# Normalising and transposing each image chunk once and repeating it by DMA, in an attention and convolution kernel

### What does this kernel compute?

```python
def reference(x, qkv_w, proj_w, proj_b, weight_coord, radius, weights):
    x = x + attention(group_norm(x), qkv_w, proj_w, proj_b)
    # make_kernels: kernels[c] = sum over 4 points p of weights[c, p] * tent[p]   (11x11)
    kernels = make_kernels(weight_coord, radius, weights)
    x = x + conv2d(group_norm(x), kernels[:, None], padding=5, feature_group_count=384)
    return x
```

### Which lines change?

A chunk is normalised once by ScalarE (scale and shift of the group norm alone, without the point's weight), transposed once (one 128x128 block), and copied from PSUM to SBUF. SyncE then writes it to a DRAM buffer and reads it back four times in one transfer (a repeating read), so that each point has its copy on 32 partitions. GpSimd multiplies the 128x512 tile by the weights of (point, channel), and four matmuls follow as before. A partition now is a (point, row, x) triple. `scale`, `turn` and the transfers run several chunks ahead of the convolution. The list `DIRECT` of a second way (repeating by ScalarE) is empty. Of image 0's chunks, 15 instead of 20 are woven beside the attention; one group list of the softmax denominators has one group more, and some places of the schedule are shifted.

```diff
-DEN_GROUPS = [..., (2, 2, 4), (2, 2, 2, 2), (2, 2, 4), (8,)]
+DEN_GROUPS = [..., (2, 2, 4), (2, 2, 2, 2), (2, 2, 2, 2), (8,)]
-Z_RING = 3
-Z_ON_ACT = ((0, 0, 1), (0, 0, 0))
+Z_RING = 4
+SPREAD_RING = 6
 ZW_RING = 4
-POOL_POINTS = 2
+DIRECT = ()
+TURN_AHEAD = 7
+IN_AHEAD = 5
+WEIGH_AHEAD = 1
+SCALED_RING = 4
+TURNED_RING = 6
+Z_ON_ACT = ((0, 0, 1), (0, 0, 1))
...
-CONV_FROM = 82.5
-CONV_BESIDE = 20
-CONV_LAST = 21
-CONV_NORM = 22
+CONV_FROM = 85.5
+CONV_BESIDE = 15
+LEADS = (4.7, 3.7, 2.2, 1.7)
+CONV_LAST = 16
+CONV_FIRST = 17
+CONV_NORM = 18
...
     def turned(b, c):
-        return [("turn", b, c), ("turn_out", b, c)]
+        ...
+        return [("turn", b, c), ("turn_out", b, c), ("z_out", b, c)]
...
     order.append(("load_y", 1))
-    for c in range(CONV_BESIDE, CONV_LAST):
-        order += conv(0, c)
-    for i in range(CT * QC):
+    order += conv_to(CONV_FIRST, 1)
+    for i in range(CT):
         order += project(1, i)
-    for c in range(CONV_LAST, CONV_NORM):
-        order += conv(0, c)
-    order += norm_y(1) + weigh_first(1)
-    for c in range(CONV_NORM, CHUNKS):
-        order += conv(0, c)
-    for c in range(CHUNKS):
-        order += conv(1, c)
+    order += conv_to(CONV_LAST, 1)
+    for i in range(CT, CT * QC):
+        order += project(1, i)
+    order += conv_to(CONV_NORM, 1)
+    first, rest = norm_y(1)[:2], norm_y(1)[2:]
+    order += first + conv_to(CONV_NORM + 1, 1) + rest + conv_to(CONV_NORM + 2, 1) + conv_to(CHUNKS * BATCHES, 2)
...
+            def z_out(b, c):
+                sp.wait_ge(turned_ready[z_on_act(b, c)], z_count(b, c))
+                n = moved_count(b, c) % TURNED_RING
+                sp.dma_start(z_rows[CHUNKS * b + c].rearrange("q (h c) -> (q h) c", c=P), turned_z[n]).then_inc(z_written[n], 16)
+
+            def z_in(b, c):
+                n = moved_count(b, c)
+                sp.wait_ge(z_written[n % TURNED_RING], 16 * (n // TURNED_RING + 1))
+                if n >= SPREAD_RING:
+                    sp.wait_ge(z_weighed, n - SPREAD_RING + 1)
+                sp.dma_start(spread_z[n % SPREAD_RING],
+                             z_rows[CHUNKS * b + c].unsqueeze(0).to_broadcast([POINTS, P // POINTS, QN])).then_inc(z_landed[n % SPREAD_RING], 16)
...
             def turn_chunk(b, c):
...
-                for at in range(ACROSS):
-                    mm = pe.transpose(ps[:, at * P:(at + 1) * P], blocks[:, at], ident_s[:])
+                    pe.wait_ge(scaled_ready, n + 1)
+                    mm = pe.transpose(ps[:, 0:P], rows, ident_s[:])
...
-            def weigh(b, c):
-                wait_weigh(act, b, c)
-                for p in range(POOL_POINTS, POINTS):
-                    rows, zw_p, scale, shift_p = weighed(b, c, p)
-                    act.activation(zw_p, rows, ACT.Identity, bias=shift_p, scale=scale).then_inc(act_weighed, 1)
+            def scale_chunk(b, c):
+                ...
+                act.activation(scaled[n % SCALED_RING].rearrange(form, h=ACROSS, x=BLOCK_X), chunk_rows(b, c), ACT.Identity,
+                               bias=shift[1][:, 0:1], scale=rstd[1][:, 0:1]).then_inc(scaled_ready, 1)
...
             def weigh(b, c):
-                wait_weigh(pool, b, c)
-                pool.tensor_tensor(pool_carrier[:, c:c + 1], halfpow[:], halfpow[:], ALU.add)
-                for p in range(POOL_POINTS):
-                    rows, zw_p, scale, shift_p = weighed(b, c, p)
-                    pool.tensor_scalar(zw_p, rows, scale, shift_p, ALU.mult, ALU.add).then_inc(pool_weighed, 1)
+                n = moved_count(b, c)
+                if n == 0:
+                    pool.wait_ge(convw_loaded, 16)
+                pool.wait_ge(z_landed[n % SPREAD_RING], 16 * (n // SPREAD_RING + 1))
+                if CHUNKS * b + c >= Z_RING:
+                    pool.wait_ge(conv_full, CHUNKS * b + c - Z_RING + 1)
+                part = spread_z[n % SPREAD_RING].rearrange("q (h c) -> q h c", c=P)
+                pool.tensor_tensor(z[(CHUNKS * b + c) % Z_RING], part, convw_s[:, c // CHUNKS_CT].unsqueeze(1).to_broadcast([P, ACROSS, P]),
+                                   ALU.mult).then_inc(z_weighed, 1)
...
             def turn_out(b, c):
...
-                dve.tensor_copy(z[:, c % Z_RING], side[BANK["turn", b, c]][:].rearrange("q (h c) -> q h c", c=P)).then_inc(z_ready[0], 1)
+                dve.wait_ge(turned, turn_place(b, c) + 1)
+                if n >= TURNED_RING:
+                    dve.wait_ge(z_written[n % TURNED_RING], 16 * (n // TURNED_RING))
+                dve.tensor_copy(turned_z[n % TURNED_RING], side[BANK["turn", b, c]][:, 0:P]).then_inc(turned_ready[0], 1)
```

More of the change, by code:

```diff
@@ L36 @@
 ADD_HEADS = 2
-DEN_GROUPS = [(8,), (4, 2, 2), (4, 4), (4, 2, 2), (8,), (8,), (4, 4), (4, 4), (2, 2, 4), (2, 2, 2, 2), (2, 2, 4), (8,)]
+DEN_GROUPS = [(8,), (4, 2, 2), (4, 4), (4, 2, 2), (8,), (8,), (4, 4), (4, 4), (2, 2, 4), (2, 2, 2, 2), (2, 2, 2, 2), (8,)]
 MAX_UNITS = HG * KT
@@ L49 @@
 CHUNKS_CT = IMG // CHUNK_ROWS
-Z_RING = 3
-Z_ON_ACT = ((0, 0, 1), (0, 0, 0))
+Z_RING = 4
+SPREAD_RING = 6
 ZW_RING = 4
-POOL_POINTS = 2
+DIRECT = ()
+DIRECT_AHEAD = 3
+COPIES = 3
+TURN_AHEAD = 7
[4 more added lines that the diff above has]
+Z_ON_ACT = ((0, 0, 1), (0, 0, 1))
 ACROSS = 4
@@ L87, in window_of, with direct, turn_place, moved_count @@
     return next(w for w, window in enumerate(WINDOWS) if row in window[2])
+def direct(b, c):
+    return b == BATCHES - 1 and c in DIRECT
+def turn_place(b, c):
+    order = sorted(range(CHUNKS), key=lambda n: (n - (DIRECT_AHEAD if direct(b, n) else TURN_AHEAD), n))
+    return CHUNKS * b + order.index(c)
+def moved_count(b, c):
+    return sum(not direct(n // CHUNKS, n % CHUNKS) for n in range(CHUNKS * b + c))
+def direct_count(b, c):
+    return sum(direct(n // CHUNKS, n % CHUNKS) for n in range(CHUNKS * b + c))
 def z_on_act(b, c):
@@ L95, in z_count @@
 def z_count(b, c):
-    return sum(z_on_act(b, c) == z_on_act(n // CHUNKS, n % CHUNKS) for n in range(CHUNKS * b + c + 1))
+    return sum(z_on_act(b, c) == z_on_act(n // CHUNKS, n % CHUNKS) and not direct(n // CHUNKS, n % CHUNKS)
+               for n in range(CHUNKS * b + c + 1))
 def window_bank(b, ct, w):
@@ L107, in window_count, with window_chunk @@
     return (CT * b + ct) * WINDOWS_CT + w + 1
+def window_chunk(b, ct, w):
+    return CHUNKS * b + ct * CHUNKS_CT + WINDOWS[w][2][-1] // CHUNK_ROWS + 1
 DEN_LAG = 3
@@ L123, in sum_free @@
     return same[-1] + 1 if same else 0
-GN_LINKS = [5, 6]
+GN_LINKS = [5, 5]
 MEAN_READ = 2
@@ L170, in norm_y, with upto, turns_until @@
     def norm_y(b):
-        return group_norm(b, 1) + [("norm_weights", b)]
-    def weigh_first(b):
-        return [("weigh", b, c) for c in range(ZW_RING)]
+        return group_norm(b, 1)
+    made = {"conv": CONV_BESIDE, "scale": 0, "turn": 0, "z_in": 0, "weigh": 0}
+    def upto(name, chunk, images):
+        new = range(made[name], max(made[name], min(chunk + 1, CHUNKS * images)))
+        made[name] += len(new)
+        at = {turn_place(*divmod(n, CHUNKS)): divmod(n, CHUNKS) for n in range(BATCHES * CHUNKS)} if name in ("scale", "turn") else {}
+        return [at.get(n, divmod(n, CHUNKS)) for n in new]
+    def turns_until(n, images):
+        keys = [m - (DIRECT_AHEAD if direct(*divmod(m, CHUNKS)) else TURN_AHEAD) for m in range(CHUNKS * images)]
+        return sum(key <= n for key in keys) - 1
     def project(b, i):
@@ L179, in turned, with conv @@
     def turned(b, c):
-        return [("turn", b, c), ("turn_out", b, c)]
+        if direct(b, c):
+            return [("repeat", b, c), ("turn", b, c), ("weigh_out", b, c)]
+        return [("turn", b, c), ("turn_out", b, c), ("z_out", b, c)]
     def values(b, t):
         return [("v", b, t, ct) for ct in range(CT)] + [("v_out", b, t)]
[L185 to L194, removed]
+    def conv(b, c, images):
+        n = CHUNKS * b + c
+        jobs = ended(b, c - 1)
+        last = turns_until(n, images)
+        for at in upto("turn", last, images):
+            jobs += [("scale",) + to for to in upto("scale", turn_place(*at) + 1, images)]
+            jobs += turned(*at)
+        jobs += [("z_in",) + at for at in upto("z_in", n + IN_AHEAD, images) if not direct(*at)]
+        jobs += [("weigh",) + at for at in upto("weigh", n + WEIGH_AHEAD, images) if not direct(*at)]
         jobs += [("conv", b, c)]
@@ L198, in conv, with conv_to @@
         return jobs
+    def conv_to(end, images):
+        return [job for at in upto("conv", end - 1, images) for job in conv(*at, images)]
     def ended(b, c):
@@ L329, in schedule @@
     start = CONV_FROM
-    spread(start - 5, start, weigh_first(0))
-    spread(start, LAST, [job for c in range(CONV_BESIDE) for job in conv(0, c)])
+    place(start - 10, ("load_w",))
+    each = (LAST - start) / CONV_BESIDE
+    for n in range(CHUNKS):
+        at = start + min(n, CONV_BESIDE) * each + max(n - CONV_BESIDE, 0) * LATE_EACH
+        for name, lead in zip(("scale", "turn", "z_in", "weigh"), LEADS):
```

(190 more changed lines are left out.)

### What did one profiled run look like?

One profiled execution on the slowest core, in us unless ns is written; L12 is line 12 of the kernel. 1 busy time (PEld: TensorE's weight loads), 2 busy tenths in 40 slices (PEclk: granted clock), 3 DMA queues, 4 the chain that ended last, 5 costly groups with the idle time before them and its releaser, 6 DMA issues.

```text
span 531.5 us, 8478 instructions; the slowest of 8 cores (528.3 to 531.5 us)
## 1 busy us (share of the span) xinstructions
PE 513.4 (97%) x2878; PEld 345.9 (65%) x2878; DVE 374.4 (70%) x631; ACT 310.4 (58%) x603; POOL 395.1 (74%) x310
## 2 busy tenths in 40 slices
PE   5979999999999999999999999999999999998997
PEld 5868655644565456677665666544467776787997
DVE  3689996676766777656587668777765678674654
ACT  2811665678665665667656645566877687406450
POOL 5510499989999789999997996799997454317560
PEclk9999999999999999999999999999999999998999
DMA  7381381015500253006070005410000101301111
GB/s 221 89 196 41 121 193 46 2 60 123 135 6 9 74 120 81 1 2 190 23 167 22 1 22 120 108 35 1 22 3 21 41 2 60 120 0 41 41 41 40
DMA packets 21027, 35.08 MB, mean 66 GB/s; under 512 B 7224, under 2 KB 9720, under 8 KB 20984
## 3 DMA queue, kind: packets, MB, share of 16 engines
q1 hardware_dynamic: 20840, 34.15, 24.4%
q10 hardware_dynamic: 144, 0.39, 0.4%
HBM read 12.23 MB, written 3.24 MB: 29 GB/s over the span
## 4 chain that ended last, share of the span: by engine, by line
PE 76%; DVE 9%; DMA 6%; SPq 4%; ACT 2%; issue 2%; POOL 1%; ACTq 0%; DVEq 0%; POOLq 0%
PE acc_o L1058 14%; PE side L1118 9%; PE side L1043 8%; PE side L1022 8%; DVE halfmax L1539 7%; PE side L1010 6%; PE score_t L1043 5%; PE score_t L1022 4%; PE acc_d L1070 4%; SPq L940 3%; PE side L1153 3%; PE score_t L1098 2%; DMA qp<-maxrow 2%; PE score_t L1153 2%; PE side L1098 2%
## 5 line engine op out<-in xcount | busy, mean ns | idle before, releaser
L1539 DVE TENSOR_REDUCE halfmax<-side 128x1 f32<-128x512 f32 x236 | 155.5, 682 | 57.7 <-PE side L1022 57.0
L807 POOL TENSOR_TENSOR probsum<-probsum,probs 128x1024 f32<-128x1024 f32 x72 | 170.4, 2433 | 0.0
L1283 ACT ACTIVATE probs<-side 128x512 f32<-128x512 f32 x232 | 132.0, 601 | 56.4 <-PE side L1043 54.5
L807 POOL TENSOR_TENSOR probsum<-probs 128x1024 f32<-128x1024 f32 x48 | 114.0, 2406 | 51.5 <-ACT probs L1283 51.5
L1022 PE MATMUL side<-kp,qp 96*128 96x512 f32 x236 | 96.1, 418 | 2.5 <-DMA qp<-stage 1.9
L1043 PE MATMUL side<-qp,kp 97*128 97x512 f32 x232 | 93.4, 410 | 0.8 <-DMA qp<-maxrow 0.4
L1539 DVE TENSOR_REDUCE halfmax<-score_t 128x1 f32<-128x512 f32 x121 | 80.8, 681 | 17.2 <-PE score_t L1022 17.1
L1058 PE MATMUL acc_o<-probs,v 128*32 128x512 f32 x768 | 92.3, 598 | 0.0
L1283 ACT ACTIVATE probs<-score_t 128x512 f32<-128x512 f32 x121 | 72.2, 601 | 33.4 <-PE score_t L1043 32.0
L1022 PEld LDWEIGHTS side<-kp,qp 96*128 96x128 f32 x236 | 44.4, 189 | 36.6 <-issue 19.6
L1118 PE MATMUL side<-tent,stage 128*128 128x182 f32 (+5 forms) x288 | 55.5, 337 | 0.0
(11 more groups left out here) (187 smaller groups left out, 784.0 us busy)
## 6 DMA issues: line engine op xcount, KB each, us to landing
qp<-stage SPq DMA_DIRECT2D x72, 128.0 KB, 2.4
kp<-zw SPq DMA_DIRECT2D x69, 128.0 KB, 2.4
rden<-den_rows SPq DMA_DIRECT2D x11, 256.0 KB
attn<-in_x SPq DMA_DIRECT2D x4, 512.0 KB, 4.5
y_first<-in_x SPq DMA_DIRECT2D x6, 256.0 KB, 5.9
y_first<-in_x SPq DMA_DIRECT2D x3, 512.0 KB, 6.8
out_y<-y_first SPq DMA_DIRECT2D x3, 512.0 KB, 2.7
v<-in_x SPq DMA_DIRECT2D x3, 512.0 KB, 5.6
```

The lines of the kernel that those rows point to most:

```text
L807: e.tensor_tensor(total, before, probs[:, u % PROB_RING, heads, :], ALU.add).then_inc(done, 1)
L1283: act.activation(probs[:, u % PROB_RING, j, :], side[BANK["scores", u, j]][:], ACT.Exp, scale=SCALE).then_inc(exp_done, 1)
L1539: dve.tensor_reduce(halfmax[:, half, col, keys:keys + 1], side[BANK["smax", a, k]][:], AX.X, ALU.max).then_inc(smax_read, 1)
```

### What were the times without the change?

| what | before |
|---|---|
| time, median of 3 runs (lowest to highest) | 533.51 us (533.18 to 534.43) |
| profiled execution: its time / span of its slowest core | 533.33 us / 531.5 us |
| TensorE busy over the span | 513.4 us (97%) |
| GpSimd / VectorE / ScalarE busy | 395.1 / 374.4 / 310.4 us |
| chain that ended last: share of TensorE, DMA | 76%, 6% |
| mean granted TensorE clock of the cores | 0.990 to 1.000 |

### Faster or slower?

New time over old: 1.087, so slower.

The changed kernel takes 580.66 us (median of 4 runs, 579.91 to 581.35); the kernel before, run beside it, takes 533.97 us. The ratio is 1.087, 95% interval 1.084 to 1.090: slower by about 47 us, and far outside the forecast range of 513 to 528 us. Some executions, whatever the kernel, run a few per cent longer on some cores at a lower granted clock; ratios are taken without them.

A forecast was written before the change was run, and what follows sets the result against it. TensorE was taken to bound the kernel where the change acts. Transposes saved 15.8 us, less 1.0 us for a denominator group and 1.0 us of idle TensorE, gave a 13.8 us gain: likeliest 519.5 us, range 513 to 528 us.

The forecast's parts named there:

- the bound of the convolution: Where the change acts: TensorE busy nine tenths or more of nearly every slice; in the last image alone in the chain.
- The transposes left out: Chunk transposes on TensorE: one of four stays, taking about 0.33 us from each of 48 chunks, 15.8 us of work.
- one more group of denominators: Softmax denominators: one more group, whose eight matmuls took 1.0 us in the chain elsewhere, a loss of 1.0 us.
- GpSimd's product of a chunk and its point weights: 128x512 tile per chunk on GpSimd: 1.3 us with its wait, below the 1.46 us TensorE then needs on average.
- The failed step: Two transfers per chunk: those of 128 KB take 2.4 us to land; six buffers hide that once the stream runs.
- The start of the last image: Shift to first convolution: about 8 us, before 4.9; first-image chunks fill the time, only 1 us more of idle TensorE.
- The way to the other side: Write and repeating read, or GpSimd beside VectorE, too slow: 2.1 us per chunk, near 535 us; chance of slower 0.13.
- the 13.8 us forecast: Whole kernel: gain of 15.8 - 1.0 - 1.0 = 13.8 us, with 519.5 us the likeliest time.
- 1.0 us more was forecast: Idle TensorE at the start of the second image: only 1 us more counted, as first-image chunks fill the time.

### Why was the prediction wrong?

The main cause: the repeating read, written with the four points as its slowest dimension, ran on 4 of the 16 DMA engines and so, with the write of the chunk, took 2.78 us per chunk, where TensorE needs 1.5 us (35.5 us of work for the last 24 chunks). With nothing but the order of the read's dimensions turned (32 rows, each four times; the tent and the weights follow that order), so that it runs on 16 engines, the kernel took about 527 us (ratio to before 0.9865, 0.9834 to 0.9896) instead of 580.66 us; with the read cut into two halves, both on 2 engines, it took 692.57 us (one run). A write issued two chunks earlier left it at 581.3 us (one run).

- Named as the bound of the convolution: TensorE, with transposes and convolutions in turn. Right for the kernel before. After the change it waits for GpSimd's product, and GpSimd, idle for 88.6 us ahead of its products, for the read. The granted TensorE clock, a mean of 0.89 of full speed from 515 to 545 us, goes with that idling: TensorE is busy for 20.2 of these 30 us, where in the kernel before it was busy all the time from 500 to 515 us at 1.00. That the slower matmuls only stretch into time that the read leaves empty is argued, not shown.
- The transposes left out were to give back 15.8 us of TensorE work, less 1.0 us for one more group of denominators. This term held: with the read on 16 engines TensorE is busy for 499.1 us on one core (span 521.5 us), against 513.4 us before, 14.3 us less.
- GpSimd's product of a chunk and its point weights was estimated at 1.3 us with its wait; it takes 1.27 us undisturbed. Right.
- The failed step: that transfers "of 128 KB take 2.4 us to land, and six buffers hide that once the stream runs". That took the read for a latency, priced by transfers that run on 16 engines. Buffers hide a latency; they do not raise a throughput, and the write issued two chunks earlier won nothing. What the runs showed in its place is a throughput: 128 packets of 80 ns, divided by the engines that the read runs on, are 2.56 us per chunk on 4 engines and 5.1 us on 2, and the write's share comes on top (beats of 2.78 and 5.4 us). Six buffers can't hide a beat that is longer than TensorE's 1.5 us.
- The start of the last image was put at about 8 us from the norm to the first convolution. With 16 engines it is 8.8 us, and TensorE is idle for 0.9 us of it, as the chunks left of the first image fill the time; with 4 engines it is 11.4 us, with 3.3 us idle.
- The way to the other side was named, transfers (or GpSimd beside VectorE) that can't keep the pace, but at 2.1 us per chunk and 535 us, for the last 24 chunks alone, without saying what would slow them. It was the transfers, at 2.78 us, and the reads delay the attention as well: 15 us are lost ahead of the second image's group norm, 33 us behind it. With 16 engines that norm ends at 471.3 us, with 4 at 495.9 us.
- What stays: even on 16 engines about 7 us are won, not the 13.8 us forecast. On the core with 521.5 us, TensorE is idle for 22.4 us, against 18.1 us before; 1.0 us more was forecast and it is 4.3 us more. Of it, 2.7 us lie in the last 24 chunks (38.2 us with 35.5 us of work), where GpSimd waits for reads, and 2.9 us between 430 us and the norm, where the kernel before had 0.9 us. So this core gains 10.0 us; the kernel gains less, as in its other four executions the slowest core takes 524.1 to 526.9 us. That the transfers' load (the DMA engines are 0.75 busy at 231 GB/s between 485 and 515 us) makes those waits is argued, not shown; no run took it away.

The Trainium skill, "DMA: Bandwidth & Descriptors", section "Why a DMA increments its semaphore by 16 and not by 1", says that a DMA runs on the largest number of engines up to 16 that divides the slowest dimension (of size over 1) of both its source and its destination. The traces agree: slowest dimensions of 4, 2 and 32 in the source gave 4, 2 and 16 engines by the completion marks. The same page of the Trainium skill, "Rules for kernel authors", warns that a leading broadcast dimension confines the whole DMA to at most as many engines as there are copies, which is what happened here: four copies, four engines.

### What carries over to other kernels?

Price a transfer that recurs by its throughput: packets, divided by the engines that it really runs on, against the beat of the stage; ring depth only helps against latency. Put a large dimension first and the repetition second in a repeating read. The kernel before held the sign: its read of the denominators, of the same form, had 4 packets in flight and no landing time on its line. In the changed kernel a DMA share of two to three tenths, near 4/16, while GpSimd waited for DMA, said the same.

### What did the runs show of the hardware?

- One DMA engine moved a 2 KB packet of the repeating read every 80 ns, about 25.6 GB/s (2,048 B / 80 ns). Four engines gave the floor of 100 GB/s, two that of 49 GB/s.
- The narrow read slowed the wide transfers behind it. Of the 64 KB write, 12 parts landed by 1.8 us and 4 near 7.5 us; with the read on 2 engines it was 14 and 2. So the late parts are as many as the engines of the read, and the write counts as landed with the last of them. That they are the same engines is inferred from these counts, as the trace names no engine.
